# One gelu in place instead of two, router weights read in steps, and down gathers that write PSUM in a row

**Profiler page.** The page is one execution under the profiler, slowest core; times in us unless marked ns, Lnnn a source line. Parts: engine busy times, 40 slices in busy tenths (PEclk is TensorE's granted clock), DMA queues, the critical chain, the costliest instruction groups (busy, mean ns, idle before and its releaser), DMA issues.

```text
span 922.4 us, 45508 instructions
## 1 busy us (share of the span) xinstructions
PE 770.1 (83%) x20896; PEld 559.5 (61%) x20896; DVE 654.2 (71%) x1889; ACT 546.2 (59%) x984; POOL 0.2 (0%) x4
## 2 busy tenths in 40 slices
PE   3799898989989988989898988989798888766571
PEld 2356556856677656856676656855586556753561
DVE  4868595679758875789768774879667663769443
ACT  4384856766676657766777547765677427532431
POOL 0000000000000000000000000000000000000000
PEclk9799898999989998999999898989999878966885
DMA  9400000000000000000000000000000000000000
GB/s 232 159 2 2 25 3 4 3 28 2 4 26 26 4 3 26 3 27 3 4 26 27 2 4 26 4 26 2 5 26 5 2 4 27 3 3 2 26 4 24
DMA packets 4861, 19.22 MB, mean 21 GB/s; under 512 B 1088, under 2 KB 1600, under 8 KB 4032
## 3 DMA queue, kind: packets, MB, share of 16 engines
q1 hardware_dynamic: 4672, 16.32, 5.7%
HBM read 12.13 MB, written 4.19 MB: 18 GB/s over the span
## 4 chain that ended last, share of the span: by engine, by line
PE 65%; DVE 13%; ACT 12%; issue 9%; DMA 0%; DVEq 0%; ACTq 0%
PE bank L636 16%; PE bank L645 10%; PE ring L598 6%; PE ring L717 6%; ACT tokT L374 6%; PE ring L775 5%; PE ring L616 5%; PE ring L743 4%; PE ring L602 3%; PE ring L758 3%; ACT pT L329 2%; DVE bn L423 2%; PE ring L625 2%; DVE ydn L484 1%; ACT ydn L367 1%
## 5 line engine op out<-in xcount | busy, mean ns | idle before, releaser
L329 ACT ACTIVATE pT<-bank,shift,k_scale 128x512 f32<-128x512 f32 x256 | 185.5, 774 | 129.8 <-PE bank L636 129.3
L636 PE MATMUL bank<-qT,kT 64*128 64x512 f32 x512 | 173.7, 686 | 14.1 <-ACT pT L329 11.1
L645 PEld LDWEIGHTS bank<-vv,pT 128*64 128x64 f32 x4096 | 134.2, 142 | 47.4 <-issue 40.3
L645 PE MATMUL bank<-vv,pT 128*64 128x65 f32 x4096 | 148.7, 229 | 4.6 <-issue 4.6
L636 PEld LDWEIGHTS bank<-qT,kT 64*128 64x128 f32 x512 | 51.0, 195 | 47.9 <-ACT pT L329 27.2
L374 ACT ACTIVATE tokT<-tok 128x512 f32<-128x512 f32 x64 | 64.7, 1094 | 21.1 <-DVE tok L563 21.0
L775 PE MATMUL ring<-ga,tok 64*32 64x32 f32 x4096 | 50.8, 206 | 31.4 <-issue 29.3
L775 PEld LDWEIGHTS ring<-ga,tok 64*32 64x32 f32 x4096 | 44.7, 117 | 46.3 <-issue 39.9
L717 PE MATMUL ring<-gb,xq 32*32 32x64 f32 x4096 | 57.2, 243 | 18.3 <-issue 14.6
L717 PEld LDWEIGHTS ring<-gb,xq 32*32 32x32 f32 x4096 | 50.7, 143 | 33.4 <-issue 23.4
L556 DVE STREAM_TRANSPOSE ga<-ring 128x512 f32<-128x512 f32 x64 | 65.2, 1075 | 3.2 <-PE ring L602 2.7
(11 more groups left out here) (122 smaller groups left out, 1209.6 us busy)
## 6 DMA issues: line engine op xcount, KB each, us to landing
xin<-in_x SPq DMA_DIRECT2D x8, 512.0 KB, 4.1
out<-ydn SPq DMA_DIRECT2D x8, 512.0 KB, 2.8
wdn<-in_w_down SPq DMA_DIRECT2D x1, 2048.0 KB, 22.2
gb<-in_a_up SPq DMA_DIRECT2D x2, 512.0 KB, 8.6
gb<-in_b_up SPq DMA_DIRECT2D x2, 512.0 KB, 12.0
ga<-in_a_down SPq DMA_DIRECT2D x2, 512.0 KB, 14.9
ga<-in_b_down SPq DMA_DIRECT2D x2, 512.0 KB, 18.2
bdn<-in_bias_down SPq DMA_DIRECT2D x1, 512.0 KB, 22.6
```

The source lines that it names most:

```text
L329: A.activation(pT[:, n % RING, :], banks[h][:, :], ACT.Exp, bias=shift[:, 0:1], scale=k_scale[b % 2][:, i % T, h:h + 1]).then_inc(S["probs ...
L636: M(banks[h][:, :], kT[DH * h:DH * h + DH, kt * P:(kt + 1) * P], qT[DH * h:DH * h + DH, qh * BANK:(qh + 1) * BANK], start=True, stop=True) ...
L645: last = M(banks[2 + h][G * j:G * j + G, VW * q:VW * q + VW], pT[:, i % RING, P * q + G * j:P * q + G * j + G], vv[b % 2][:, kt, h, :], st ...
```

**Old kernel.**

- time, median of 3 runs: 920.92 us (917.15 to 924.78)
- profiled execution: its time, its span: 924.3 us, 922.4 us
- TensorE matmul (PE) busy: 770.1 us (83%)
- TensorE weight load (PEld) busy: 559.5 us (61%)
- VectorE (DVE) busy: 654.2 us (71%)
- ScalarE (ACT) busy: 546.2 us (59%)
- mean granted TensorE clock: 0.916
- chain that ended last: PE 65%, DVE 13%, ACT 12%, issue 9%
- of it, by line: PE L636 16%, PE L645 10%, PE L598 6%, ACT L374 6%, PE L743 4%

**Task.**

```python
def attention(x):                      # 2 heads of 64
    xn = layernorm(x, ln_g, ln_b)
    q, k, v = heads(xn @ Wq.T), heads(xn @ Wk.T), heads(xn @ Wv.T)
    q, k = rmsnorm(q, q_gamma) * 64 ** -0.5, rmsnorm(k, k_gamma)
    return merge(softmax(q @ k.T) @ v) @ Wo.T + bo

def kmoe(x_flat, W_router, A, B, scale, bias, d_in1, d_in2, d_out1, d_out2, top_k):
    vals, idx = top_k(x_flat @ W_router.T, 2)            # 64 experts
    probs = softmax(vals)
    xs = x_flat.reshape(-1, d_in1, d_in2)
    Y = einsum('nkoi,nij,nkpj->nkop', A[idx], xs, B[idx])
    return einsum('nkop,nk->nop', Y, probs).reshape(-1, d_out1 * d_out2) * scale + bias

def ffn(x):                            # 8 x 128 tokens of 1024 values = 32 x 32
    h = kmoe(x_flat, W_up, A_up, B_up, ...)              # 32 x 32 -> 64 x 64
    h = gelu(h, approximate=False)
    return kmoe(h, W_down, A_down, B_down, ...)          # 64 x 64 -> 32 x 32

x = x + layernorm(attention(layernorm(x)))
x = x + layernorm(ffn(layernorm(x)))
```

**Modification.**

1. `hgelu` is gone. `gelu` works in place on `hid`, in four steps of 1024 elements instead of eight of 512, and waits for a pair of `stage2` copies. `tokT` is gone.
2. `dlogits` takes its weights from `hid[:, :, p]`, 64 elements that lie 64 elements apart, instead of the contiguous `tokT[:, p, :]`.
3. A down gather writes 128 contiguous elements of the bank; the copy out of the bank reads them in steps of 128 elements.
4. The list of steps has a new order.
5. One more wait ahead of the sum `x2`; VectorE itself gives that signal.

```diff
 STEADY = []
 for _word in """
...
-qkv.7/2 gather_a.6 gather_a.7 values.18/1 values.19/1 stage1.3 oT.0/1 scores.12/1 stage2.0 end.3/-1 stage2.1 gelu.0 wo.0/1
-gelu.1 stage2.2 gelu.2 gelu.3 stage2.3 gelu.4 gelu.5 end.4/-1 gelu.6 gelu.7 scores.13/1 values.20/1 values.21/1 values.22/1
-values.23/1 values.24/1 dlogits.0 dlogits.1 rms.0/2 scores.14/1 dlogits.2 dlogits.3 dlogits.4 dlogits.5 scores.15/1 dlogits.6
-dlogits.7 values.25/1 values.26/1 top2.1 values.27/1 values.28/1 prob.1 values.29/1 values.30/1 hgelu.0 values.31/1 kT.0/2
-route.1 kT.1/2 hgelu.1 spread.1 oT.1/1 qT.0/2 qT.1/2 dgather_b.0 dgather_a.0 dgather_a.1 dgather_a.2 dgather_b.1 dgather_a.3
-hgelu.2 wo.1/1 dgather_a.4 dgather_a.5 dgather_b.2 dgather_b.3 hgelu.3 dgather_a.6 dgather_a.7 dgather_b.4 scores.0/2 norm_y.0/1
...
+scores.11/1 stage1.3 qkv.5/2 scores.12/1 stage2.0 stage2.1 gelu.0 qkv.6/2 qkv.7/2 values.20/1 stage2.2 stage2.3 end.1/-1 gelu.1
+rms.0/2 gelu.2 gelu.3 scores.13/1 values.21/1 values.22/1 values.23/1 dlogits.0 dlogits.1 dlogits.2 dlogits.3 scores.14/1
+end.2/-1 dlogits.4 dlogits.5 dlogits.6 dlogits.7 scores.15/1 oT.0/1 top2.1 kT.0/2 route.1 kT.1/2 values.24/1 values.25/1
+values.26/1 dgather_a.0 prob.1 dgather_a.1 dgather_b.0 dgather_b.1 values.27/1 dgather_b.2 dgather_a.2 dgather_a.3 dgather_a.4
...
-            last = copy(to, bank.rearrange("q (k g e) -> q k g e", k=2, e=4))
+            last = copy(to, bank.rearrange("q (e k g) -> q k g e", e=4, k=2))
...
                 elif step == "gelu":
-                    act.wait_ge(S["ring_by_D"], EMPTIED["stage2", b, i]["D"])
-                    A.activation(hid_block(tokT, i), hid_block(hid, i).rearrange("q g p -> q p g"), ACT.Gelu).then_inc(S["gelu_ready"], 1)
-                elif step == "hgelu":
-                    act.wait_ge(S["gelu_ready"], 8 * (b + 1))
-                    A.activation(hid[:, 16 * i:16 * i + 16, :], hid[:, 16 * i:16 * i + 16, :], ACT.Gelu).then_inc(S["hid_ready"], 1)
+                    act.wait_ge(S["ring_by_D"], EMPTIED["stage2", b, 2 * i + 1]["D"])
+                    both = hid.rearrange("q (s g) p -> q s g p", s=2)[:, :, 8 * i:8 * i + 8, :]
+                    A.activation(both, both, ACT.Gelu).then_inc(S["gelu_ready"], 1)
...
                     dve.wait_ge(S["norm_y_applied"], 2 * (b + 1))
+                    if b >= 2:
+                        dve.wait_ge(S["out_ready"], b - 1)
...
-                            last = M(bank[G * h:G * h + G, e:BANK:4], table[:, (4 * i + e) * F1:(4 * i + e + 1) * F1], tokens,
+                            last = M(bank[G * h:G * h + G, P * e:P * e + P], table[:, (4 * i + e) * F1:(4 * i + e + 1) * F1], tokens,
                                      start=True, stop=True)
...
                     if i == 0:
-                        pe.wait_ge(S["gelu_ready"], 8 * (b + 1))
+                        pe.wait_ge(S["gelu_ready"], 4 * (b + 1))
...
-                            last = M(ring_bank(step, b, p % 2)[to:to + G, 0:E], tokT[G * h:G * h + G, p, :], wdn[G * h:G * h + G, p, :],
+                            last = M(ring_bank(step, b, p % 2)[to:to + G, 0:E], hid[G * h:G * h + G, :, p], wdn[G * h:G * h + G, p, :],
                                      start=(p < 2), stop=(p >= F1 - 2))
...
                         emptied("dgather_a", b, 7)
-                        pe.wait_ge(S["hid_ready"], 4 * (b + 1))
```

More of the change, by code:

```diff
@@ L58 @@
 for _word in """
[L59 to L62, removed]
@@ L63 @@
-gather_b.6 qkv.1/2 gather_b.7 values.14/1 values.15/1 qkv.2/2 qkv.3/2 gather_a.0 gather_a.1 scores.10/1 stage1.0 qkv.4/2
-gather_a.2 qkv.5/2 values.16/1 values.17/1 gather_a.3 qkv.6/2 end.2/-1 stage1.1 scores.11/1 gather_a.4 gather_a.5 stage1.2
-qkv.7/2 gather_a.6 gather_a.7 values.18/1 values.19/1 stage1.3 oT.0/1 scores.12/1 stage2.0 end.3/-1 stage2.1 gelu.0 wo.0/1
-gelu.1 stage2.2 gelu.2 gelu.3 stage2.3 gelu.4 gelu.5 end.4/-1 gelu.6 gelu.7 scores.13/1 values.20/1 values.21/1 values.22/1
-values.23/1 values.24/1 dlogits.0 dlogits.1 rms.0/2 scores.14/1 dlogits.2 dlogits.3 dlogits.4 dlogits.5 scores.15/1 dlogits.6
@@ L68 @@
-dlogits.7 values.25/1 values.26/1 top2.1 values.27/1 values.28/1 prob.1 values.29/1 values.30/1 hgelu.0 values.31/1 kT.0/2
-route.1 kT.1/2 hgelu.1 spread.1 oT.1/1 qT.0/2 qT.1/2 dgather_b.0 dgather_a.0 dgather_a.1 dgather_a.2 dgather_b.1 dgather_a.3
-hgelu.2 wo.1/1 dgather_a.4 dgather_a.5 dgather_b.2 dgather_b.3 hgelu.3 dgather_a.6 dgather_a.7 dgather_b.4 scores.0/2 norm_y.0/1
-dstage1.0 dstage1.1 scores.1/2 norm_y.1/1 dstage1.2 values.0/2 values.1/2 dgather_b.5 norm_y.2/1 values.2/2 dstage1.3 norm_y.3/1
@@ L72 @@
-values.3/2 dgather_b.6 dgather_b.7 scores.2/2 norm_y.4/1 dstage2.0 dstage2.1 norm2.0/1
+values.1/1 values.2/1 norm1.0/2 norm1.1/2 values.3/1 dstage2.4/-1 scores.3/1 dstage2.5/-1 scores.4/1 dstage2.6/-1 norm2.2
+norm2.3 scores.5/1 dstage2.7/-1 values.4/1 values.5/1 values.6/1 values.7/1 xt.0 xt.1 scores.6/1 values.8/1 logits.0 end.0/-1
+top2.0 scores.7/1 xq.0 values.9/1 route.0 xq.1 prob.0 norm1.2/2 values.10/1 values.11/1 norm1.3/2 values.12/1 gather_b.0
+gather_b.1 gather_b.2 gather_b.3 values.13/1 values.14/1 values.15/1 scores.8/1 gather_b.4 gather_b.5 xnT.0/2 gather_b.6
@@ new lines @@
+scores.9/1 values.16/1 values.17/1 spread.0 gather_b.7 gather_a.0 scores.10/1 gather_a.1 stage1.0 gather_a.2 qkv.0/2 qkv.1/2
+values.18/1 gather_a.3 xnT.1/2 stage1.1 gather_a.4 qkv.2/2 qkv.3/2 gather_a.5 values.19/1 stage1.2 qkv.4/2 gather_a.6 gather_a.7
+scores.11/1 stage1.3 qkv.5/2 scores.12/1 stage2.0 stage2.1 gelu.0 qkv.6/2 qkv.7/2 values.20/1 stage2.2 stage2.3 end.1/-1 gelu.1
+rms.0/2 gelu.2 gelu.3 scores.13/1 values.21/1 values.22/1 values.23/1 dlogits.0 dlogits.1 dlogits.2 dlogits.3 scores.14/1
@@ new lines @@
+end.2/-1 dlogits.4 dlogits.5 dlogits.6 dlogits.7 scores.15/1 oT.0/1 top2.1 kT.0/2 route.1 kT.1/2 values.24/1 values.25/1
+values.26/1 dgather_a.0 prob.1 dgather_a.1 dgather_b.0 dgather_b.1 values.27/1 dgather_b.2 dgather_a.2 dgather_a.3 dgather_a.4
+values.28/1 dgather_a.5 dgather_a.6 values.29/1 dgather_b.3 dgather_b.4 dgather_b.5 values.30/1 dgather_b.6 dgather_a.7
+dgather_b.7 values.31/1 spread.1 dstage1.0 dstage1.1 wo.0/1 oT.1/1 dstage1.2 dstage1.3 qT.0/2 end.3/-1 qT.1/2 wo.1/1 dstage2.0
+norm_y.0/1 scores.0/2 norm_y.1/1 dstage2.1 scores.1/2 norm_y.2/1 dstage2.2 values.0/2 end.4/-1 dstage2.3 norm_y.3/1 scores.2/2
@@ L73 @@
+norm_y.4/1 norm2.0/1 norm2.1/1
 """.split():
@@ L194, in build_program @@
         tok = sb("tok", [P, G * F1])
-        tokT = sb("tokT", [P, F1, G])
         ydn = sb("ydn", [P, T, C])
@@ L200, in build_program @@
         stage = [a[:, 2048 * i:2048 * i + 2048] for a in (gb, ga) for i in range(2)]
-        gamma_rows = tokT[:, 0:4, :].rearrange("p a b -> p (a b)").rearrange("p (k c) -> p k c", k=2)
+        gamma_rows = tok[:, 0:2 * C].rearrange("p (k c) -> p k c", k=2)
         lg = sb("lg", [P, E])
@@ L236, in build_program @@
                  "ring_filled", "ring_by_A", "ring_by_D", "gap_ready", "gap_exp", "hot_ready",
-                 "spread_ready", "gelu_ready", "hid_ready", "out_ready", "out_stored", "dve_chain"]
+                 "spread_ready", "gelu_ready", "out_ready", "out_stored", "dve_chain"]
         S = {n: sem(n) for n in names}
@@ L258, in evacuate_gather, with hid_block @@
             to = (dn_a if stage == "dgather_a" else dn_b).rearrange("q g (k e) -> q k g e", k=2)[:, :, :, 4 * i:4 * i + 4]
-            last = copy(to, bank.rearrange("q (k g e) -> q k g e", k=2, e=4))
+            last = copy(to, bank.rearrange("q (e k g) -> q k g e", e=4, k=2))
             last.then_inc(S["ring_by_" + who], 1)
-        def hid_block(array, i):
+        def hid_block(i):
             g = 32 * (i % 2) + 8 * (i // 2)
-            return array[:, g:g + 8, :] if array is hid else array[:, :, g:g + 8]
+            return hid[:, g:g + 8, :]
         @block.sync
@@ L562, in _ @@
                     for f in (2 * i, 2 * i + 1):
-                        V.tensor_tensor(hid_block(hid, f), filled(step, b, f).rearrange("q (g p) -> q g p", g=8),
+                        V.tensor_tensor(hid_block(f), filled(step, b, f).rearrange("q (g p) -> q g p", g=8),
                                         bup[:, :].unsqueeze(1).broadcast_to([P, 8, F1]), ALU.add).then_inc(S["ring_by_D"], 1)
```

**Predicted.** TensorE was taken to bound the kernel, busy 83% of the span and holding 65% of the last-ending chain. Gelu, gathers, router weights and order summed as 921 - 18 - 15 + 4 - 5 = 887 us, range 860 to 920.

**After the run.** Faster: a run takes 2.8% less time than it did.

The changed kernel takes 891.11 us (median of 4 runs, 888.22 to 894.33), the kernel before on the same chip 919.03 us: a ratio of 0.9718, with a 95% interval of 0.9668 to 0.9768. The profiled execution has a span of 888.9 us. The forecast was a gain of 34 us, which is near; the terms behind it were not right.

The account below looks back on a forecast made before the run.

Parts of the forecast that it names:

- The gelu: Down router: its products waited 31 us in all for ScalarE's transposing gelu; with half the work there, 18 us less.
- The router weights: Down router: stepped weights cost 17.6 ns per product as in the up layer, against 15.8 contiguous; 2048 products, 4 us more.
- way to end slower: Router weights load at half speed, 32 us more; stepped copies hold the ring, gathers give nothing: 935 us; slower had chance 0.09.
- The gathers: Down gathers: without stepped PSUM writes, 1024 products at 34 instead of 57 ns would save 23 us; 15 us taken.
- The discount: Down gathers: 15 us taken of 23, as copies now reading in steps may double in time and become the limit.
- The order: New list of steps: 5 us gained, an estimate without a row.

**Why the prediction came out right, and which of its terms were wrong.**

The time was right, 887 us forecast and 891.1 us measured, but by luck: three terms were too small, a loss by 31 us and two gains by 16 and 9 us, and most of it cancelled. The kernel before was taken to the kernel after in steps, each timed as a ratio to the kernel before (1% is 9.2 us):

| step | ratio after it | its worth | forecast |
|---|---|---|---|
| single gelu in place, contiguous weights | 0.9627 | -34 us | -18 us |
| router weights in steps | 1.0007 | +35 us | +4 us |
| gathers in rows | 0.9866 | -13 us | -15 us |
| new order | 0.9718 | -14 us | -5 us |

The intervals of the ratios are 0.3 to 0.8% to either side, so a step is known to within some 5 to 9 us.

**The main cause.** The single gelu is the largest gain, 34 us, and the stepped weights that it forces on the router take all of it back: with these two alone, the kernel took 917.97 us against 917.36. What remains comes from the gathers in rows and the new order, 13 and 14 us; the table adds up to 26 us and the medians lie 28 us apart, within the noise of the steps. With contiguous router weights the changed kernel took 857.22 us instead of 891.11; that kernel feeds the router other elements and only prices the load.

**The gelu was mis-sized, 18 us for 34.** The argument was that ScalarE loses the 64.7 us of transposing gelu and that the router's products wait less for it; that was right. The 18 us were a share of 31 us of waiting, which had been counted twice (engine, line, waited for: us in total, times, longest):

```profile
PEld ring L743 <- ACT tokT L374: 16.2, 7, 4.6
...
PE ring L743 <- ACT tokT L374: 15.2, 7, 4.5
```

These are the same 7 waits, seen on two rows of one engine, so there were 15 to 16 us, and counted once the term would have been smaller still. What made the gain larger was left out. The clock is one part. In one turn TensorE was busy for 1.90 us of the 4.6 us in which ScalarE finished the gelu; then the granted clock was 0.50, its level of 1.2 GHz, for 3.4 us, and four score products took 2.74 us instead of 1.06, 128 router products 3.13 us instead of 2.02: 2.8 us lost behind the wait. With the gelu shortened alone, the mean clock in the middle 580 us rose from 0.96 to 0.99, by estimate 0.03 x 580 = 17 us of TensorE at full speed. Repeated runs of the kernel before give less: for each 0.01 of mean clock its span is 4.6 us shorter (13 runs on one chip) or 6.5 us (7 runs on another), so the rise of the run's mean from 0.921 to 0.940 would be 9 to 13 us. The other part is the waits: of the router's matmuls for the gelu, 15.2 to 2.6 us, and of the score products for ScalarE's exponentials, 11.1 to 7.1 us. Together that is 26 to 34 us by estimate. The parts overlap and were not timed apart, and the two profiled executions lie 43 us apart instead of 34, so how the gain divides between clock and waits stays open.

Two rows of the kernel before would have given a larger term. The line of the transposing gelu held 6% of the chain that ended last, some 55 us, which is a ceiling for what its own time can give, as TensorE had work beside it; with the gelu shortened alone ScalarE's share of the chain fell from 12% to 3%. And with the second gelu, 15 of ScalarE's 32 table loads of 1.28 us went, so that its busy time fell by 80 us, from 546.2 to 466.0, and not by 64.7.

**The router weights were mis-sized, 4 us for 35.** The prediction put them at 4 us because the up layer reads weights in steps too and issues a product every 17.6 ns. That row was no measure for this one. There, a load has 32 columns 128 bytes apart, and its mean is 143 ns in both traces; here it has 64 columns 256 bytes apart, and in the changed kernel the load takes 246 ns in the mean, against 135 ns with contiguous weights put in its place. A product comes every 38 ns instead of every 15.8. Whether the number of columns, their distance or the smaller tiles make the up layer cheaper was not tried. The prediction's way to end slower had the weights load at half speed, 32 us more; that came true, at 46 us by spacing and 35 to 37 us in the time. What kept the kernel from ending slower was the part that this way had left at 18 us, the gelu, and the gathers, which it had put at nothing.

The Trainium skill, Advanced Engine Details and Errata, section SBUF Cachelines, says that accesses need at least two hits on a 16-byte line, else a "performance penalty". The trace agrees: weights 256 bytes apart load in 246 instead of 135 ns, and before, ScalarE's gelu that read in such steps took 1094 ns for 512 elements, against 1051 ns for 1024 contiguous ones.

**The gathers were sized about right, by a discount that stood for the wrong reason.** The reading was that a stepped write into PSUM keeps two column halves from overlapping: written in a row, the products come every 28 ns instead of 57, and every 1.75/32 = 55 ns with the old gathers put back. That the stepped write costs this is shown; whether it costs it by keeping the halves apart, or by slowing each of them, no run separates. The prediction took 15 us of the 23 that the nearest row promised; by spacing it was 30, and runs gave 13 to 19 us in three settings. The discount was for the copies, which were to become the limit because they read in steps. They did become a limit, but not for that reason: the copies that read PSUM in steps of 512 bytes take 596 to 598 ns on ScalarE and 684 to 689 ns on VectorE, where contiguous reads took 594 to 595 and 688 to 689. VectorE's eight copies of a turn take 8 x 0.687 = 5.5 us either way, while the sixteen gathers now take 16 x 0.22 = 3.6 us. The copies' wait for products fell from 65 us to 23 us, and their share of the chain rose from nothing to 13 us (from 3 to 19 us where the gathers alone were changed): by estimate, about half of the 30 us is lost there.

The Trainium skill, Advanced Engine Details and Errata, section PSUM Cachelines, says that "Every two consecutive elements should be contiguous for best throughput" in matmuls. The trace agrees for the products; for copies out of PSUM these runs show no such price.

**The order** was an estimate without a row, 5 us, and measured 14 us. The changed kernel with the old order took 908.07 us, ratio 0.9866 against 0.9718. The traces differ in TensorE's idle time in the middle 580 us, 50 us against 40, and one wait that fell is that of the down products' weight loads for VectorE's copies, 15.6 to 2.5 us. That this wait is the gain of the order is not shown.

**What to carry to other kernels.**

A layout change moves a price between engines: count the stepped access again at the place it moves to, by the number of columns and the pace there, and not by another line that reads fewer columns at a shorter step. A wait of TensorE costs more than its length when the granted clock falls behind it (here it was 0.50 for 3.4 us in one turn and stayed up in others), so look at the clock right after each long wait. To size what a shorter step on another engine can give, read that step's share of the chain as the ceiling, beside the waits for it. Waits of matmuls and of weight loads on the same releaser are one wait, not two.

**What the runs showed of the hardware that was not expected.**

- A float32 load of 64 weight columns takes 135 ns contiguous and 246 ns with 256 bytes from column to column, and a stream of 64x64 products over four quarters of the array falls from one instruction per 15.8 to 17.3 ns to one per 38 ns.
- Products of 64 columns with a float16 stationary operand, writing 128 elements each, come every 57 ns when they write every fourth element of a PSUM bank and every 28 ns when they write in a row.
- ScalarE and VectorE read a PSUM bank in steps of 512 bytes at the same price as in a row (596 to 598 against 594 to 595 ns on ScalarE, 684 to 689 against 688 to 689 ns on VectorE, 512 float32 elements).
